# A projected sequence u laid out by chunk instead of by channel, in a fused S4D + gated FFN kernel

**Profiler page.** The page is one execution under the profiler, slowest core; times in us unless marked ns, Lnnn a source line. Parts: engine busy times, 40 slices in busy tenths (PEclk is TensorE's granted clock), DMA queues, the critical chain, the costliest instruction groups (busy, mean ns, idle before and its releaser), DMA issues. The chain is left out here.

```text
span 1743.2 us, 30539 instructions; the slowest of 8 cores (1724.7 to 1743.2 us)
## 1 busy us (share of the span) xinstructions
PE 1522.1 (87%) x11205; PEld 1172.4 (67%) x11205; DVE 1239.8 (71%) x2965; ACT 696.7 (40%) x1356; POOL 518.7 (30%) x678
## 2 busy tenths in 40 slices
PE   5999987679999984799999999999999985577797
PEld 3777765456666553677877777777777863466575
DVE  5789999993637205676677676777767676899994
ACT  6999874423231115233333333333333223212322
POOL 3544441000000000444333334344444441212323
PEclk9999998879999996899999999999999997788898
DMA  3224547479899986123666667566555522999981
GB/s 105 72 73 122 163 133 210 137 187 230 220 228 225 256 212 220 49 67 93 156 155 153 160 161 169 145 169 165 138 139 137 154 97 59 335 318 315 319 301 49
DMA packets 183078, 296.20 MB, mean 170 GB/s; under 512 B 18248, under 2 KB 96456, under 8 KB 180880
## 3 DMA queue, kind: packets, MB, share of 16 engines
q1 hardware_dynamic: 133680, 256.42, 53.6%
q10 hardware_dynamic: 48032, 33.29, 7.0%
q0 software_dynamic: 1216, 4.52, 0.9%
HBM read 258.14 MB, written 103.15 MB: 207 GB/s over the span
## 5 line engine op out<-in xcount | busy, mean ns | idle before, releaser
L1631 POOL TENSOR_TENSOR rstdc<-varc,minus_half 128x1 f32<-128x1 f32 x192 | 153.7, 801 | 711.0 <-DVE varc L1436 711.0
L69 PE MATMUL zp<-g_hi,gw_hi 128*128 128x512 f32 x512 | 206.1, 403 | 26.7 <-DVE gw_lo L1535 26.7
L69 PE MATMUL zp<-g_hi,gw_lo 128*128 128x512 f32 x512 | 201.7, 394 | 0.0
L69 PE MATMUL zp<-g_lo,gw_hi 128*128 128x512 f32 x512 | 200.9, 392 | 0.0
L1922 DVE SCALAR_TENSOR_TENSOR mixed<-expert,gate,mixed 128x1024 f32<-128x1024 f32 x112 | 165.4, 1477 | 8.8 <-DVE mixed L1922 0.9
L872 PE MATMUL yp<-taps,u 128*64 128x128 f32 x1024 | 141.7, 407 | 9.9 <-DMA taps<-kernel_d 6.8
L1374 ACT ACTIVATE hp<-hp,gate_bias 128x512 f32<-128x512 f32 x64 | 42.4, 662 | 248.4 <-PE hp L69 248.4
L69 PEld LDWEIGHTS zp<-g_hi,gw_hi 128*128 128x128 f32 x512 | 97.3, 190 | 45.8 <-DVE gw_lo L1535 26.9
L1350 ACT ACTIVATE work<-zp,half_bias 128x512 f32<-128x512 f32 x64 | 44.0, 688 | 195.4 <-PE zp L69 195.4
L1502 DVE SCALAR_TENSOR_TENSOR work<-work 128x512 f32<-128x512 f32 x64 | 44.2, 691 | 107.1 <-ACT work L1352 107.1
L1006 DVE TENSOR_TENSOR scan_a<-scan_same,states 128x64 f32<-128x64 f32 x248 | 55.8, 225 | 83.1 <-ACT states L929 74.6
(11 more groups left out here) (295 smaller groups left out, 3804.6 us busy)
## 6 DMA issues: line engine op xcount, KB each, us to landing
expert<-tw_d SPq DMA_DIRECT2D x128, 512.0 KB, 8.0
tw_d<-in_TW1T SPq DMA_DIRECT2D x64, 512.0 KB, 13.5
tw_d<-in_TW2T SPq DMA_DIRECT2D x64, 512.0 KB, 15.0
taps<-kernel_d SPq DMA_DIRECT2D x32, 512.0 KB, 7.1
pg_out<-powers_d SPq DMA_DIRECT2D x128, 128.0 KB, 6.1
y_d<-y_s ACTq DMA_DIRECT2D x32, 512.0 KB, 8.9
y_t<-y_d SPq DMA_DIRECT2D x64, 256.0 KB, 13.5
xc<-in_x SPq DMA_DIRECT2D x64, 256.0 KB, 9.6
```

Of the source, the lines that this page charges most:

```text
L69: done = nc.tensor.matmul(out_, a, b, start=(first and k == 0 and m == 0), stop=(last and k == pairs - 1 and m == 2))
L1631: nc.gpsimd.tensor_tensor(rstdc[:, which, i], varc[:, which, i], s.minus_half[:, :], ALU.pow).then_inc(root[which], 1)
```

**Starting point.**

- time before, median of 3 runs: 1754.4 us (1743.54 to 1762.83)
- the profiled execution: its time: 1744.99 us
- its span (slowest core; cores 1724.7 to 1743.2): 1743.2 us
- mean granted clock of TensorE, by core: 0.945 to 0.952
- busy: TensorE / VectorE / ScalarE / GpSimd: 87% / 71% / 40% / 30%
- stores of u (L537): 29 to 267 us
- products of take_in (L834): 277 to 529 us
- products of give_out with the taps (L872): 359 to 648 us

**Task.**

```python
x_in = layernorm(x) @ in_W.T + in_b                 # 8192 x 512: u of the kernel
u = swapaxes(x_in)                                  # channel by time
k = 2 * real(einsum('hn,hnl->hl', Ceff, exp(dtA * arange(L))))   # a long filter per channel
y = irfft(rfft(u) * rfft(k)) + u * D_skip           # causal convolution along time
y = gelu(y); z = glu_W @ y; y = a * sigmoid(g); out = y @ out_W.T + out_b + ...
x = x + layernorm(out)
x = x + layernorm(gated_ffn(layernorm(x)))          # weights mixed from 8 experts by a gate
```

**Modification.** The tile u has its two free axes exchanged: from channel, chunk to chunk, channel. ScalarE's store of a chunk, which wrote 512 elements 256 bytes apart, writes 512 neighbours. TensorE reads the 64 chunks of one channel 2 KB apart, where they were neighbours: in `take_in` as the moving operand, in `give_out` as the stationary one.

```diff
-                        nc.scalar.activation(u[:, :, c], up[:, c % 2, :], ACT.Copy).then_inc(u_stored, 1)
+                        nc.scalar.activation(u[:, c, :], up[:, c % 2, :], ACT.Copy).then_inc(u_stored, 1)
@@ take_in
                                 last = nc.tensor.matmul(xp[rows, n % 2, at:at + CH], v[:, n % 2, j, m, rows],
-                                                        u[:, (n * PAIR + j) * Q + q, :],
+                                                        u[:, :, (n * PAIR + j) * Q + q],
                                                         start=True, stop=True, skip_group_check=True)
@@ give_out
-                                nc.tensor.matmul(yp[CH * h:CH * h + CH, slot, pair, k], u[:, g * Q + q, :],
+                                nc.tensor.matmul(yp[CH * h:CH * h + CH, slot, pair, k], u[:, :, g * Q + q],
                                                  taps[:, tile % TR, :, k * Q + q], start=True, stop=False, skip_group_check=True)
@@
-            u = sb("u", [P, D, CH])
+            u = sb("u", [P, CH, D])
```

**Predicted.** The prediction took TensorE, then VectorE from 150 us, to bound the projection, and TensorE phases 2 and 3 of the convolution. Exposed stream 14 + weight loads 5 - store 2 = 17 us on 1754.4 gave 1771 us, range 1751 to 1800.

**Outcome.** New time over old: 1.049, so slower.

The changed kernel takes 1839.3 us in the median, against 1757.1 us for the kernel before beside it: ratio 1.049, 95% interval 1.0443 to 1.0536, slower. The ratio is taken from undisturbed executions alone, and the medians from all of them, some of which ran with one half of the chip at a lower clock. The time lies outside the range of the forecast. In the profiled executions the span grew from 1743.2 to 1838.8 us, 95.6 us.

What follows compares the result with a forecast made beforehand.

Steps and rivals of the forecast that it cites:

- A strided stream runs at half the rate of neighbours: take_in's stream of u (L834): a pair of groups goes from 0.56 to 1.0 us, 0.43 more.
- The term was 14 us: Convolution phases 2 and 3, up to 530 us: 32 pairs exposed on busy TensorE, 0.43 us more each, 14 us.
- In the first two phases of the convolution, which only take in, TensorE has room: Phases 0 and 1, to about 358 us: TensorE busy 32 of 40 and 28 of 50 us, so no loss counted.
- The weight loads of u in give_out get 45 ns longer: give_out (L872): about 45 ns more per load, mostly hidden; 5 of the 46 us for 1,024 loads counted.
- The store saves 0.5 us per chunk but 2 us in all: Projection: ScalarE's 64 stores of u save about 0.5 us each; ScalarE leads neither stretch, so 2 us of gain.
- The rival: Reads 2 KB apart cost TensorE nothing, faster store ends the projection 8 us earlier: 1746 us; no separate chance given.

Runs made afterwards that it cites:

- run 562: Not a follow-up run: a count, the 562 records that TensorE ran from 30 to 150 us in the kernel before, against 597 with the store alone changed.

**Why the prediction was wrong.**

The forecast was 1771 us, range 1751 to 1800; the changed kernel took 1839.3 us against 1757.1 for the kernel before, ratio 1.049 (beside the runs below the kernel before took 1745.3 or 1746.5 us). The main cause: in take_in TensorE streams 64 elements exactly 2 KB apart. The 32 matmul records that take in a pair of groups then occupy TensorE for 2.05 us instead of 0.56, and other engines' operations beside the stream take longer: ScalarE's copy of 128x512 into v 1.4 us in the median, VectorE's product of 128x1024 1.7 us. With both reads of u on neighbours again (only the store changed) the kernel took 1741.3 us, with the read of take_in alone at 2 KB 1829.0 us, and with both reads at 2 KB 1839.3 us: of these 98 us the stream of take_in costs about 88 and the weight loads of give_out about 10. With both reads 2064 bytes apart, 16 bytes more than 2 KB, it took 1747.9 us, ratio 1.0011, and with 1984 bytes 1748.6 us, ratio 1.0026. So nearly all of the loss hangs on the exact 2 KB.

Point by point:

- **A strided stream runs at half the rate of neighbours, and a pair takes 1.0 us.** This was read in the kernel before from give_out's products with the taps, whose elements lie 64 bytes apart: 405 ns against 287 for 128 neighbouring columns. The step that failed is carrying that price from 64 bytes to 2048. At 64, 1984 and 2064 bytes the pair takes 1.05 to 1.07 us, close to the forecast 1.0. At 1024 and 2048 bytes it takes 2.04 and 2.05. The term was 14 us, 32 pairs of the phases that give out and take in with 0.43 us more each; at 1.49 us more it would have been 48. The traces have 44 us more between the first and the last give_out, 10 of them from the weight loads.
- **By the Trainium skill, SBUF — State Buffer, section Specifications (TRN2)**, SBUF has 16-byte lines and each access that crosses to a new line pays. The trace agrees in that 64 bytes apart cost more than neighbours (pair 1.07 against 0.56 us). By that rule alone 64, 1984, 2048 and 2064 bytes would cost the same; the runs show 2.05 us at 2048, and the measurement decides.
- **In the first two phases of the convolution, which only take in, TensorE has room, so nothing is lost there.** 54 us were lost there, between the first take_in and the first give_out, more than in the rest. TensorE kept idle time (busy 30.6 of 50 us from 310 to 360 us even after the change), but the limit of that stretch was VectorE, busy 45.7 of these 50 us before. The step that failed is asking only about TensorE's own time. VectorE's operations took longer beside the stream: a table product of 1024 columns went from 1.22 to 2.9 us where it met one, the tables were done at 333 instead of 310 us, the scan behind them took 72 us until the first give_out instead of 49, and the first give_out, before which TensorE waited 6.8 us for that scan, started at 405.4 instead of 358.9 us. With the weight loads of give_out on neighbours it still started at 405.9; at 64, 1984 and 2064 bytes it started at 355 us. That VectorE was the link is read from this wait and from VectorE's busy time, 94.8 of the 100 us from 310 to 410. No run slowed VectorE by itself, and the room alone would not have held the longer stream: from 270 to 360 us TensorE was idle for 30 us before, and 32 pairs with 1.49 us more each need 48. How the 54 us divide between the two is not shown.
- **By the Trainium skill, SBUF — State Buffer, section "SBUF: two separate sides"**, TensorE, ScalarE and VectorE's own pair of ports never wait for another engine. Here ScalarE was held up by TensorE's stream: its copy from PSUM into v, which touches nothing of u, took 2016 ns in the median with the stream at 2048 bytes, 2050 ns at 1024, and 597 to 604 ns at 64, 1984 and 2064. The measurement decides.
- **The weight loads of u in give_out get 45 ns longer, 5 us in all.** At 64 and 1984 bytes they rose from 152 ns to 199 and 197 in the median, at 2048 bytes to 252. At 2 KB beside the stream they moved the last give_out by 10 us (729.6 to 739.5) and the time by as much. Right in kind, half of the size.
- **The store saves 0.5 us per chunk but 2 us in all, since TensorE is the limit of the projection.** The store fell from 1100 to 593 ns as said, but the stage ended 7 us earlier, and with the new store alone the kernel took 1741.3 us against 1745.3, ratio 0.9963. A TensorE busy 29.9 of 30 us was not at its rate: with the faster store it ran 597 records from 30 to 150 us where it had run 562, busy 120 and 119.75 of 120 us. Its matmuls are modelled as 0.39 us long and start 0.23 us apart, which covers gaps of some tenths. ScalarE, busy 115.5 of 120 us, was the limit: from 40 to 150 us TensorE's weight loads waited 12.7 us for it, and with the fast store ScalarE waited 10.7 us for TensorE instead.
- **The rival, reads that cost nothing and a projection that ends 8 us earlier, 1746 us,** had the end of the projection nearly right (7 us) and the reads wrong.

With the spacing that the forecast had in effect priced (64 bytes), the kernel came out at 1749.8 us, ratio 1.0027, about 4 us over the kernel before where the forecast had 17. Against the run with the store alone the reads cost 8.5 us there (11 by the ratios), not the 14 + 5 of the forecast, so it counted too much of them as exposed even at the distance at which its price was right; why is not shown.

What stays open: why 1024 and 2048 bytes are the bad distances. The runs would fit a place in the memory that repeats at a divisor of 1024 bytes and is shared with the other engines, with 16 bytes past it enough to leave it; no run shows such a place. No stream 128 to 512 bytes apart was tried. The one weight load at 256 bytes, of the states on 32 partitions, took 189 ns, near the 197 and 199 at 1984 and 64 bytes and not the 252 at 2048.

**What to carry to other kernels.**

Price a strided read by a row with the same distance, not only with the same kind of access: here a stream of 64 float32 elements 1024 or 2048 bytes apart took about twice the time of one 64, 1984 or 2064 bytes apart. If a tile must be read across a row of 1 or 2 KB, lay it out in short blocks (the complete kernel with blocks of 16 channels took 1749.8 us) or try a row padded by 16 bytes, of which only the reads were run here (1747.9 us). Ask of each stretch which engine limits it and what it shares with the engine that the change touches; and read TensorE's pace from how many records it runs in a stretch, not from its busy share, and look for who waits for whom.

**What the runs showed of the hardware.**

- A stream of TensorE can hold up other engines' operations. With the stream at 1024 or 2048 bytes, ScalarE's eviction of 128x512 from PSUM into SBUF took 2.0 us instead of 0.60, and VectorE's 128x1024 product, where it met a stream, 2.9 us instead of 1.22. In the timeline shown, the eviction and a VectorE product ended within 0.3 us of the stream's end.
- 16 bytes made the difference: at 2064 bytes the stream took 295 ns a record and the eviction 597 ns; at 2048 bytes 440 and 2016.
- ScalarE writing 512 elements 256 bytes apart took 1100 ns, in runs of 64 bytes or as neighbours 592.
